# Projection stage of a decoder layer: key products on 32-row tiles, gates inside a tap's matmul, reversed long taps, split first loads

**Profiler page.** The page is one execution under the profiler, slowest core; times in us unless marked ns, Lnnn a source line. Parts: engine busy times, 40 slices in busy tenths (PEclk is TensorE's granted clock), DMA queues, the critical chain, the costliest instruction groups (busy, mean ns, idle before and its releaser), DMA issues.

```text
span 510.6 us, 8321 instructions
## 1 busy us (share of the span) xinstructions
PE 401.5 (79%) x2952; PEld 293.4 (57%) x2952; DVE 323.2 (63%) x1050; ACT 159.2 (31%) x267; POOL 39.3 (8%) x77
## 2 busy tenths in 40 slices
PE   1979999788973699984245689897998979887992
PEld 0647677467962699971023355565656546564672
DVE  2043464677999823368763576676897588777635
ACT  1252523512345211142021124422433244413430
POOL 7000000002980000000000000000000000000000
PEclk9989999997997555575555969999899989999997
DMA  7460201039653900000000000000020000000000
GB/s 246 105 186 1 42 0 22 1 75 296 166 145 88 119 3 3 3 2 0 1 1 27 15 21 1 0 22 0 2 62 2 21 0 21 0 0 1 22 2 21
DMA packets 48305, 22.23 MB, mean 44 GB/s; under 512 B 17768, under 2 KB 47632, under 8 KB 48016
## 3 DMA queue, kind: packets, MB, share of 16 engines
q1 hardware_dynamic: 31760, 13.40, 10.9%
q10 hardware_dynamic: 16512, 8.39, 6.0%
HBM read 18.64 MB, written 3.15 MB: 43 GB/s over the span
## 4 chain that ended last, share of the span: by engine, by line
PE 49%; DVE 31%; issue 9%; DMA 5%; ACT 3%; SPq 2%; DVEq 0%; ACTq 0%; POOL 0%
PE bank L460 9%; PE bank L493 5%; PE bank L691 5%; PE bank L699 5%; PE bank L721 5%; PE bank L733 4%; PE bank L442 4%; DVE prod L1430 3%; DVE inv L1432 3%; DVE as_t L1410 2%; DVE as_t L1232 2%; DVE nt L1143 2%; DVE nt L1142 2%; DVE as_t L1223 2%; DVE sm L1144 2%
## 5 line engine op out<-in xcount | busy, mean ns | idle before, releaser
L699 PEld LDWEIGHTS bank<-w_sb,as_t 128*128 128x128 f32 x512 | 61.0, 194 | 23.0 <-issue 18.8
L699 PE MATMUL bank<-w_sb,as_t 128*128 128x128 f32 x512 | 63.9, 280 | 5.0 <-ACT as_t L1002 5.0
L1002 ACT ACTIVATE as_t<-bank,cb 128x512 f32<-128x512 f32 x64 | 43.4, 687 | 76.0 <-PE bank L691 60.8
L691 PE MATMUL bank<-as_t,w_sb 128*128 128x512 f32 x128 | 66.5, 648 | 0.0
L1410 DVE SCALAR_TENSOR_TENSOR as_t<-bank,as_t 128x128 f32<-128x128 f32 x128 | 36.0, 344 | 23.4 <-PE bank L699 21.1
L460 PE MATMUL bank<-wtap,xc_pad 128*128 128x384 f32 x128 | 47.0, 514 | 3.8 <-DVE wtap L1157 3.8
L721 PE MATMUL bank<-vb,early 32*32 32x32 f32 x512 | 29.9, 236 | 11.7 <-DMA early<-inverses 11.7
L442 PE MATMUL bank<-ident,as_t 128*128 128x128 f32 (+1 forms) x64 | 12.1, 319 | 33.8 <-DVE as_t L1232 15.7
L1201 DVE TENSOR_TENSOR as_t<-bank,masks 128x512 f32 (+1 forms) x32 | 21.3, 690 | 26.7 <-PE bank L493 26.7
L460 PEld LDWEIGHTS bank<-wtap,xc_pad 128*128 128x128 f32 x128 | 25.0, 202 | 20.3 <-issue 4.3
L721 PEld LDWEIGHTS bank<-vb,early 32*32 32x32 f32 x512 | 28.2, 151 | 13.1 <-issue 12.3
(11 more groups left out here) (221 smaller groups left out, 647.5 us busy)
## 6 DMA issues: line engine op xcount, KB each, us to landing
toep<-taps_long ACTq DMA_DIRECT2D x8, 1024.0 KB, 7.0
toep<-x SPq DMA_DIRECT2D x8, 256.0 KB, 2.8
early<-x SPq DMA_DIRECT2D x4, 256.0 KB, 4.6
w_sb<-w SPq DMA_DIRECT2D x1, 1024.0 KB
w_sb<-w SPq DMA_DIRECT2D x2, 512.0 KB
blocks<-as_t SPq DMA_DIRECT2D x16, 64.0 KB, 2.0
early<-blocks SPq DMA_DIRECT2D x1, 1024.0 KB, 4.9
toep<-ctx_in SPq DMA_DIRECT2D x4, 256.0 KB, 3.4
```

The source lines that it names most:

```text
L691: pe.matmul(ps[4 + half][:, :], w1_sb[:, e, half * 128:half * 128 + 128], x2_c.rearrange("p b t -> p (b t)"), start=True, stop=True).then_ ...
L699: last = pe.matmul(bank(6 + e % 2)[:, b, :], hid[:, e % 2, half, b * L:(b + 1) * L], w2_sb[:, e, half, :], start=(half == 0), stop=(half = ...
L1002: act.activation(hid[:, e % 2, half, :], ps[4 + half][:, :], ACT.Relu, bias=c_of("b1", 2 * e + half)).then_inc(s["hid_ready"], 1)
```

**Old kernel.**

| | us |
|---|---|
| median of three runs | 513.18 |
| span of the profiled execution | 510.6 |
| TensorE matmuls, busy | 401.5 (79%) |
| VectorE, busy | 323.2 (63%) |
| ScalarE, busy | 159.2 (31%) |
| projection matmuls (L460), 128 records | 47.0 |
| key products (L493), 128 records | 31.1 |
| one mask of products (L1201), 128x512 | 0.69 |

**Task.**

```python
# B, L, D = 16, 128, 128; H = 4 heads of 32; fp32 throughout
q_in = silu(causal_dwconv(x @ Wq, wq_conv))        # 4 taps; k_in and v_in alike
beta = sigmoid(x @ Wb)                             # the gates, with those of Wres
delta_out, S = delta_rule_chunkwise(q, k, v_direct, beta)   # chunks of 32, l2-normed q and k
local_long  = causal_dwconv(v_in, fir_long)        # 64 taps
local_short = causal_dwconv(v_in, fir_short)       # 5 taps
# statistics of the four sources -> gates -> mixture -> output gate -> rmsnorm -> Wo
x = layernorm(x + o @ Wo)
x = layernorm(x + rotary_retention(x, ctx))
x = layernorm(x + mixture_of_experts(x))           # 8 experts, top 2
```

**Change tried.** The keys are transposed into one `kh_c` with all heads on their own rows, and a product uses only a head's 32 rows of both operands; the loop over heads is inside the loop over sequences. The gates' weights lie behind the last tap, whose matmul, now the first, writes both. v is no longer reversed: the long taps are copied in reverse order on the chip, stored to DRAM as `taps_back`, and read from there, and the filter's result is read backwards. The loads at the start are x, then the projection's weights, then each tap by itself, then the rest, and each tap is multiplied as it comes.

```diff
-            for dst, source in ((wb[:, :], wbundle),
+            sp.dma_start(wb[:, 0:PROJ_W], wbundle[:, 0:PROJ_W]).then_inc(proj_in, 16)
+            for k in range(TAPS - 1, -1, -1):
+                sp.dma_start(wtap[:, k, :], every_partition(rbundle, RB_N + k * NQKV, NQKV)).then_inc(taps_in[k], 16)
+            for dst, source in ((cb[:, :], cbundle),
                                 (rb[:, :], every_partition(rbundle, 0, RB_N)),
-                                (wtap[:, :, :].rearrange("p t n -> p (t n)"),
-                                 every_partition(rbundle, RB_N, TAPS * NQKV)),
-                                (cb[:, :], cbundle)):
+                                (wb[:, PROJ_W:], wbundle[:, PROJ_W:])):
                 sp.dma_start(dst, source).then_inc(w_in, 16)
+            sp.dma_start(long_taps[:, 0, :], taps_long).then_inc(long_in, 16)
...
+            sp.wait_ge(s["long_ready"], 1)
+            sp.dma_start(taps_back, long_taps[:, 1, :]).then_inc(long_out, 16)
...
-            pool.memset(kh_c[:, :, :, :], 0.0).then_inc(pool_step, 1)
-            pool.memset(flip[:, :], 0.0).then_inc(pool_step, 1)
...
+                pe.matmul(pr[:, 0:PROJ_W], xc_pad[:, b, PAD:PAD + L],
+                          wtap_all[:, (TAPS - 1) * NQKV:TAPS * NQKV + 2 * H], start=True, stop=False)
+                for k in range(TAPS - 2, -1, -1):
+                    if first_tiles:
+                        pe.wait_ge(s["tap_ready"], TAPS - k)
                     first = PAD - TAPS + 1 + k
-                    pe.matmul(pr[:, 0:NQKV], xc_pad[:, b, first:first + L], wtap[:, k, :],
-                              start=(k == 0), stop=(k == TAPS - 1))
-                pe.matmul(pr[:, NQKV:NQKV + 2 * H], xc_pad[:, b, PAD:PAD + L], w_of("gates"),
-                          start=True, stop=True).then_inc(s["proj_ready"], 1)
+                    last = pe.matmul(pr[:, 0:NQKV], xc_pad[:, b, first:first + L], wtap[:, k, :],
+                                     start=False, stop=(k == 0))
+                last.then_inc(s["proj_ready"], 1)
...
-                pe.matmul(bank(3), flip[:, :], qkv_g[:, :, 2 * D:3 * D], start=True, stop=True
-                          ).then_inc(s["vrev_ps"], 1)
...
-                for h in range(H):
-
-                    pe.wait_ge(s["gram_kept"], g * 2 * H + r * H + h + 1 - H + credit["gram_kept"])
-                    for b in (2 * r, 2 * r + 1):
-                        last = pe.matmul(ps[4 + h][:, (b % 2) * 2 * L:(b % 2 + 1) * 2 * L], kh_c[:, h, b, :],
-                                         kq_c[:, b, :, :].rearrange("p k t -> p (k t)"), start=True, stop=True)
-                    last.then_inc(s["gram_ps"], 1)
+                for b in (2 * r, 2 * r + 1):
+                    for h in range(H):
+                        rows = slice(DH * h, DH * h + DH)
+                        if b == 2 * r:
+                            pe.wait_ge(s["gram_kept"], g * 2 * H + r * H + h + 1 - H + credit["gram_kept"])
+                        last = pe.matmul(ps[4 + h][:, (b % 2) * 2 * L:(b % 2 + 1) * 2 * L], kh_c[rows, b, :],
+                                         kq_c[rows, b, :, :].rearrange("p k t -> p (k t)"), start=True, stop=True)
+                        if b == 2 * r + 1:
+                            last.then_inc(s["gram_ps"], 1)
...
-                                         src[:, :, 2, k * CW + c],
+                                         src[:, :, 3, k * CW + c],
...
-                act.activation(src[:, bass.ds(g * G, G), 2, :], bank(3), ACT.Copy).then_inc(s["vrev_kept"], 1)
...
-                for h in range(H):
-                    rows = slice(DH * h, DH * h + DH)
-                    last = act.activation(kh_c[rows, h, :, :], ps[3][rows, :].rearrange("p (b t) -> p b t", b=G),
-                                          ACT.Copy)
-                last.then_inc(s["kh_cready"], 1)
+                act.activation(kh_c, bank(3), ACT.Copy).then_inc(s["kh_cready"], 1)
...
+            act.wait_ge(long_out, 16)
             toeplitz(0)
...
-                    act.activation(fir_c[:, k % 2, :, :], bank(FIR_BANKS[k % 2]), ACT.Copy).then_inc(s["fir_c"], 1)
+                    act.activation(fir_c[:, k % 2, :, :], bank(FIR_BANKS[k % 2])[:, :, ::-1], ACT.Copy
+                                   ).then_inc(s["fir_c"], 1)
...
+            dve.wait_ge(proj_in, 16)
+            dve.tensor_copy(wtap_all[:, TAPS * NQKV:], w_of("gates"))
+            for k in range(TAPS - 1, -1, -1):
+                dve.wait_ge(taps_in[k], 16)
+                dve.tensor_tensor(out=wtap[:, k, :], in0=w_of("qkv"), in1=wtap[:, k, :], op=ALU.mult
+                                  ).then_inc(s["tap_ready"], 1)
             dve.wait_ge(w_in, 16 * EARLY_LOADS)
             dve.wait_ge(s["ident_ready"], 1)
-            dve.tensor_tensor(out=wtap[:, :, :], in0=mid(w_of("qkv"), TAPS),
-                              in1=wtap[:, :, :], op=ALU.mult).then_inc(s["dve_const"], 1)
...
+            dve.wait_ge(long_in, 16)
+            dve.tensor_copy(long_taps[:, 1, :], long_taps[:, 0, ::-1]).then_inc(s["long_ready"], 1)
```

More of the change, by code:

```diff
@@ L75, in decoder_kernel @@
         ident = sb("ident", [128, 128])
-        flip = sb("flip", [128, 128])
         masks = sb("masks", [128, 2, L])
@@ L79, in decoder_kernel @@
         stat_scale = sb("stat_scale", [128, 16])
-        wtap = sb("wtap", [128, TAPS, NQKV])
+        wtap_all = sb("wtap", [128, TAPS * NQKV + 2 * H])
+        wtap = wtap_all[:, 0:TAPS * NQKV].rearrange("p (t n) -> p t n", t=TAPS)
         diag_short = sb("diag_short", [128, SHORT, 128])
@@ L102, in decoder_kernel @@
         vb = sb("vb", [128, NP, DH])
+        long_taps = vb[:, :, :].rearrange("p r d -> p (r d)")[:, 0:2 * (2 * L - 1)].rearrange(
+            "p (k n) -> p k n", k=2)
         as_t = sb("as_t", [128, NP, 2, L])
@@ L115, in decoder_kernel @@
         o_c = inv[:, :, :, :].rearrange("p a j i -> p (a j i)").rearrange("p (g b t) -> p g b t", g=NG, b=G)
-        prod_pool = wtap[:, :, :].rearrange("p t n -> p (t n)")[:, 0:2 * 128]
+        prod_pool = wtap_all[:, 0:2 * 128]
         prod = sb("prod", [128, 2 * 272])
@@ L122, in decoder_kernel @@
         kh_g = early[:, G * NQKV:G * NQKV + N].rearrange("p (b c) -> p b c", b=G)
-        kh_c = early[:, 4 * N:8 * N].rearrange("p (h b t) -> p h b t", h=H, b=G)
+        kh_c = early[:, 4 * N:5 * N].rearrange("p (b t) -> p b t", b=G)
         x_g = early[:, 8 * N:9 * N].rearrange("p (b c) -> p b c", b=G)
@@ L211, in decoder_kernel @@
         w_in = sem("w_in")
+        proj_in = sem("proj_in")
+        long_in = sem("long_in")
+        long_out = sem("long_out")
+        taps_in = [sem(f"taps_in{k}") for k in range(TAPS)]
         w_late = sem("w_late")
@@ L227, in decoder_kernel @@
         act_step = sem("act_step")
-        names = ("ident_ready pool_const act_const dve_const "
+        names = ("ident_ready pool_const act_const dve_const long_ready "
                  "xt_ps xc_ready proj_ready proj_free silu_ready zsum_ready tanh_ready sq_ready k_ready kb_ready "
-                 "vb_ready v_kept vrev_ps vrev_kept q_ps q_c kh_ps kh_cready kb_ps kb_c gram_ps gram_kept "
+                 "vb_ready v_kept tap_ready q_ps q_c kh_ps kh_cready kb_ps kb_c gram_ps gram_kept "
                  "vt_ps vc_ready short_ps short_ready fir_ps fir_c firt_ps fir_kept solved a_ps r_ready d_ps u_ready "
@@ L269, in settle @@
             eng.sem_inc(settled[who], 1)
+        taps_back = nc.dram_tensor("taps_back", (D, 2 * L - 1), F32, kind="Internal").ap()
         block = stack.enter_context(nc.Block())
-        EARLY_LOADS, LATE_LOADS = 4, 8
+        EARLY_LOADS, LATE_LOADS = 3, 8
+        PROJ_W = NQKV + 2 * H
         ROWS_HERE = 11
@@ L375, in _ @@
                 pool.memset(stat_scale[:, :].rearrange("p (a k) -> p a k", k=4)[:, :, k], scale).then_inc(pool_step, 1)
-            pool.memset(flip[:, :], 0.0).then_inc(pool_step, 1)
-            pool.wait_ge(pool_step, 12)
-            pool.affine_select(out=flip[:, :], in_=flip[:, :], compare_op=ALU.not_equal, fill=1.0, base=1 - L,
-                               pattern=[[1, 128]], channel_multiplier=1).then_inc(pool_step, 1)
+            pool.wait_ge(pool_step, 10)
             pool.affine_select(out=ident[:, :], in_=ident[:, :], compare_op=ALU.not_equal, fill=1.0, base=0,
@@ L419, in _ @@
             pool.memset(st2, 0.0).then_inc(pool_step, 1)
-            pool.wait_ge(pool_step, 15)
+            pool.wait_ge(pool_step, 12)
             def stats_of(g):
@@ L445, in _ @@
             pe.wait_ge(s["ident_ready"], 1)
-            pe.wait_ge(pool_step, 13)
+            pe.wait_ge(pool_step, 10)
             def x_transposed(g):
@@ L451, in x_transposed, with project @@
                 transposes(0, x_g).then_inc(s["xt_ps"], 1)
-            def project(g, b):
+            def project(g, b, first_tiles=False):
                 pe.wait_ge(s["xc_ready"], g + 1)
@@ L457, in project @@
                 pr = ps[1 + b % 2]
```

(45 more changed lines are left out.)

**Outcome.** The edit saved 3.0% of the run time.

The changed kernel took 498.22 us, the median of four runs from 494.02 to 499.94, beside 513.16 for the kernel before: a ratio of 0.970 (95% interval 0.966 to 0.974), 14.9 us less where 21.7 were forecast. The runs of the kernel before, on the same chip, lay within 0.24 us, those of the changed one within 5.9. The profile of the changed kernel is of its longest run, 499.94 us.

A forecast was written before the change was run, and what follows sets the result against it. TensorE was taken to set the pace through the first 110 us. Gains of 3.5 (start), 15.7 (loop) and 2.5 us (tail) summed to 21.7 us, hence 491.5 us, range 485 to 501.

The forecast's parts named there:

- The main cause: Through the first 110 us TensorE sets the pace with projections and key products, about 21.7 us a group; the change acts there.
- That products on different rows overlap: Key products on different quarters of the array overlap: 1 us for 3.56, so 5.1 us a group from the products.
- The start: At the kernel's start: small loads first, product by tap and an earlier identity matrix bring the first projection about 3.5 us earlier.
- The loop over groups: Loop over groups: 6.4 us less TensorE work a group, of which 5.5 us stays in two groups, 4.7 in the first; 15.7 together.
- The tail: After the last projection: 8.87 us of products shrink, then masks, 2.48 us for four, set the pace; gain about 2.5 us.
- The step that failed: Behind the first 110 us: the block inversion and later stages start earlier and run as they did.

**Why the prediction was right, and where its sum was not.**

**The main cause.** In the loop over groups of sequences TensorE set the pace, as forecast, and the change took work from it. Putting back the key products on all 128 rows alone, with their copies, made the kernel 506.4 us for 498.2 and moved the first store of the last group's blocks from 91.6 to 102.9 us, of 110.7 before. The products are the larger part of the gain at that place, 11.3 of 19.1 us.

**That products on different rows overlap** was argued from output products with 56 ns a record. The argument was further off than it said: each of those uses 32 columns of the array and all 128 rows (128*32 in the trace), so what had overlapped there was quarters by columns. But it came out: sixteen records of key products took 1.08 us for 3.56, a factor of 3.3, while the first head's mask could still begin only 1.29 us after the first product (1.27 before), so that one head is no quicker and four run at once. It does not hang on the order: with the two products of a head issued in a row it was 1.09 us. The Trainium skill, "TensorEngine Tiling (Array Packing)", section Theoretical Speedup, gives up to 4 for a contraction of 32; the 3.3 measured here agrees with that as a bound.

**The start**, forecast at 3.5 us, gave 3.2: the first projection began at 8.71 us for 11.95.

**The loop over groups**, forecast at 15.7 us, gave 13.9. From the end of one group's projections to the end of the next one's, the traces have 18.4, 17.0 and 16.6 us for 22.4, 21.7 and 21.8. The forecast took 6.4 us of TensorE's work out of a group and gave about 0.9 of it back to a wait for the normed keys. The wait came, with 0.60 and 0.55 us in the last two of these stretches; the work taken out was the term too large, as TensorE was busy 15.5 and 15.2 us for 20.9, so 5.4 and 5.7 less. Some of that is a projection matmul behind the products, which took 0.86 us for 0.66; the rest was not traced.

**The tail**, forecast at 2.5 us, gave 1.8 (17.8 us for 19.6 from the last projection to the store). The masks were to pace it, but the products did, since the clock was left out: TensorE has nothing to do while VectorE norms the last keys, and after that it ran at the lower of its two levels, 0.50 (the kernel before only from 101 to 105 us). From the windows view of the changed kernel (stretch, length, busy us and records of TensorE matmuls, weight loads, VectorE, ScalarE, GpSimd, then the granted clock, DMA share and GB/s):

```profile
75.00:78.00 3.00, 0.49 (x4) 0.25 (x3) 2.23 (x7) 1.13 (x3) 0.23 (x1) 1.00 0.00 0
78.00:80.00 2.00, 0.00 (x0) 0.00 (x0) 1.80 (x8) 0.00 (x0) 0.00 (x0) 0.63 0.00 0
80.00:92.00 12.00, 11.25 (x84) 8.59 (x88) 9.31 (x17) 2.99 (x3) 0.00 (x0) 0.50 0.15 23
```

The products there took 3.30 and 2.99 us, and VectorE stood idle 1.33 and 1.32 us before the last two sets of four masks. Start, loop and tail together gave 19.1 us at the first store where 21.7 were forecast.

**The step that failed** is the assumption that the block inversion and the later stages would start earlier and then run as they did. Of the 6.8 us by which the forecast gain was too large, about 2.6 were gone at the first store; the rest was lost behind it, with no term in the sum, and the time lay inside the stated 485 to 501 us because that range was wide enough, not because it had this loss in it. Up to the first expert step the stages nearly ran as before: the lead was 19.1 us at the store, 17.4 at the output products and 19.0 at 310 us. The lead fell where the blocks are loaded, which took 7.09 us for 4.87; in all six traces of kernels that read the long taps from the new place it took 6.5 to 8.1 us, in the two of the old place 4.9 and 5.1. What slows it, that place or the work beside it, was not tried. Then two expert steps, each from one group's output weights to the next one's, took 61.6 and 61.5 us for 59.0 and 57.4. A second execution of the very same program took 59.4 and 57.4 in them, so the cause is nothing that the program does each time. It is the granted clock: in the slow steps it was 0.50 for about ten us right after TensorE had waited 1.60 us for VectorE, on matmuls that VectorE then waited for; in the quick ones it fell for some three us at an earlier place that VectorE does not wait for, and with TensorE kept busy by added matmuls it did not fall at the wait at all.

The Trainium skill, "TensorE: Matmul & The Clock Gate", section What's actually happening, says that the watch on the array's activity runs freely and does not start with the kernel, so that the point at which the clock changes varies. The two traces of the changed kernel agree, with the fall at 358 and at 340 us of the same step. Its eight runs spread from 492.6 to 499.9 us, and the clock goes with the time: the mean granted clock is 0.826 in the two shortest and 0.811 to 0.819 in the four longest.

Between these two traces the two steps differ by 6.2 us. As the second execution lost 1.6 us in the first of them at yet another fall, a fall right behind the wait costs about 4 us a step. With TensorE kept busy at the waits, in both kernels, the change was worth 18.5 us instead of 14.9. Such filling is not shown to buy the difference back: the changed kernel took 496.6 us with the added matmuls in all expert steps, beside 498.2 without, and on another chip 494.6 with them in two steps, beside 495.9 without. Whether the kernel before always meets the harmless place is open: its runs spread over 0.2 to 2.7 us beside 4.7 and 5.9 of the changed one, and there is one trace of it.

**What to carry to other kernels.**

Products with a small contraction belong on their own rows of the array, with no zeros around them; look then for what the chain runs over next, here a norm on VectorE that the products had hidden. When a change makes TensorE faster, count the waits that it opens in front of TensorE, also in stages that it doesn't touch, and ask what the matmuls behind them would cost at half the clock. Take the trace of a second execution before explaining a difference that sits in untouched code.

**What was not expected of the hardware.**

Matmuls on the same 32 rows do not hold up those on other rows issued behind them: with two products of one head in a row, sixteen records took 1.09 us, with the heads alternating 1.08. And one program took 492.6 to 499.9 us, 1.5% apart, with its clock as the difference that two of its traces show in the two steps that differ most, 123.0 us together in one and 116.8 in the other.
